# Holding back GpSimd's low part of the context until VectorE has split eight maxima

**Trace summary.** The page is one execution under the profiler, slowest core; times in us unless marked ns, Lnnn a source line. Parts: engine busy times, 40 slices in busy tenths (PEclk is TensorE's granted clock), DMA queues, the critical chain, the costliest instruction groups (busy, mean ns, idle before and its releaser), DMA issues.

```text
span 965.4 us, 17228 instructions
## 1 busy us (share of the span) xinstructions
PE 902.7 (94%) x6250; PEld 746.5 (77%) x6250; DVE 485.9 (50%) x799; ACT 244.7 (25%) x453; POOL 236.2 (24%) x365
## 2 busy tenths in 40 slices
PE   3878898989897899999999999999999999999998
PEld 2757777777775678888888888878888888888887
DVE  6766878787875545555555555543332111212111
ACT  3645666666665310000000000112211001000000
POOL 6444555455533203101001100311103002100000
PEclk9899999999999899999999999999999999999999
DMA  7459666666570181001000100110101001000000
GB/s 186 116 162 230 172 161 166 160 166 161 149 199 14 49 280 52 22 22 34 31 22 22 43 22 22 65 34 33 44 22 66 22 1 44 0 0 0 27 22 27
DMA packets 43798, 74.10 MB, mean 77 GB/s; under 512 B 12378, under 2 KB 33962, under 8 KB 43762
## 3 DMA queue, kind: packets, MB, share of 16 engines
q1 hardware_dynamic: 43762, 73.61, 27.8%
HBM read 56.41 MB, written 17.01 MB: 76 GB/s over the span
## 4 chain that ended last, share of the span: by engine, by line
PE 83%; DVE 9%; DMA 2%; issue 2%; ACT 1%; POOL 1%; SPq 1%; DVEq 0%; ACTq 0%
PE banks L308 41%; PE banks L1511 32%; DVE maxima L969 3%; PE banks L1207 3%; PE banks L1230 2%; PE banks L1248 2%; DVE max_parts L976 2%; PE banks L1493 1%; DMA w_f<-in_wv 1%; DMA k_stack<-k_dram 1%; DVE x_norm L1000 1%; PE banks L1259 1%; ACT xt_parts L777 0%; DVE max_parts L981 0%; PE banks L1287 0%
## 5 line engine op out<-in xcount | busy, mean ns | idle before, releaser
L308 PE MATMUL banks<-w_parts,xt_parts 128*128 128x512 f32 x1344 | 305.9, 389 | 0.0
L308 PEld LDWEIGHTS banks<-w_parts,xt_parts 128*128 128x128 f32 x1344 | 251.9, 188 | 53.8 <-issue 1.1
L1511 PE MATMUL banks<-w_parts,h_high 128*128 (+1 forms) x896 | 240.8, 390 | 1.6 <-DVE h_low L1127 1.6
L1096 DVE SCALAR_TENSOR_TENSOR acc<-banks,gates,acc 128x512 f32<-128x512 f32 x196 | 147.2, 751 | 119.4 <-PE banks L308 119.4
L1511 PEld LDWEIGHTS banks<-w_parts,h_high 128*128 128x128 f32 x896 | 167.2, 188 | 35.9 <-DVE h_low L1127 1.8
L592 POOL TENSOR_TENSOR w_parts<-w_raw,w_parts 128x1024 fp32r<-128x1024 f32 (+1 forms) x32 | 76.4, 2393 | 416.2 <-ACT w_parts L731 416.2
L1121 DVE SCALAR_TENSOR_TENSOR y<-banks,gates,y 128x256 f32<-128x256 f32 x112 | 54.2, 484 | 235.7 <-PE banks L1511 231.4
L1511 PE MATMUL banks<-w_parts,h_low 128*128 (+1 forms) x448 | 138.0, 389 | 0.0
L969 DVE TENSOR_REDUCE maxima<-banks 112x2 f32<-112x750 f32 x128 | 117.6, 934 | 26.4 <-PE banks L1207 23.7
L731 ACT ACTIVATE w_parts<-w_raw 128x1024 fp32r<-128x1024 f32 (+1 forms) x32 | 33.6, 1058 | 354.5 <-PE banks L308 261.1
L694 ACT ACTIVATE probs<-banks 128x448 f32<-128x448 f32 x192 | 100.1, 544 | 20.9 <-PE banks L1230 18.7
(11 more groups left out here) (112 smaller groups left out, 757.6 us busy)
## 6 DMA issues: line engine op xcount, KB each, us to landing
w_raw<-in_w SPq DMA_DIRECT2D x32, 512.0 KB, 3.3
k_dram<-k_parts SPq DMA_DIRECT2D x16, 576.0 KB, 3.1
k_stack<-k_dram SPq DMA_DIRECT2D x32, 288.0 KB, 3.8
k_stack<-k_dram SPq DMA_DIRECT2D x32, 192.0 KB, 4.1
c_raw<-in_ctx_t SPq DMA_DIRECT2D x16, 375.0 KB, 3.8
k_stack<-k_dram SPq DMA_DIRECT2D x32, 96.0 KB, 4.4
b_rows<-gate_dram SPq DMA_DIRECT2D x12, 256.0 KB, 5.0
q_dram<-q_parts SPq DMA_DIRECT2D x16, 168.0 KB, 4.5
```

The costliest lines, as they stand in the source:

```text
L308: last = pe.matmul(out_ap, left(a, k), right(b, k), start=(n == 0), stop=(n == 3 * tiles - 1))
L1096: dve.scalar_tensor_tensor(out=acc[:, t, 512 * s:512 * s + 512], in0=banks[:, t % NB1, :], scalar=gate_col, in1=base[:, 512 * s:512 * s + ...
L1511: last = pe.matmul(banks[:, t % 2, :], h_part[a][:, t, 2 * c + k, :], w, start=(n == 0), stop=(n == 3 * OT - 1))
```

**Starting point.**

| what | value |
|---|---|
| time, median of 3 (lowest to highest) | 966.83 us (965.15 to 969.55) |
| the profiled execution's own time; its span in the profile | 967.49 us; 965.4 us |
| mean granted TensorE clock over the span | 0.988 of full speed |
| busy: TensorE matmul / weight load | 902.7 us (94%) / 746.5 us (77%) |
| busy: VectorE / ScalarE / GpSimd | 485.9 / 244.7 / 236.2 us |
| chain of waits that ended last: TensorE / VectorE / DMA | 83% / 9% / 2% |
| `c_low` (L580), 16 times | 29.0 us, mean 1.81 us |

**Computes.**

```python
def _L0_xattn_ref(q, kv, w_q, b_q, w_kv, b_kv, w_out, b_out):
    ...
    qp = (q @ w_q + b_q).reshape(B, Nq, H, D).transpose(0, 2, 1, 3)
    kvp = (kv @ w_kv + b_kv).reshape(B, Nkv, 2, H, D).transpose(2, 0, 3, 1, 4)
    kp, vp = (kvp[0], kvp[1])
    attn = jnp.einsum('bhqd,bhkd->bhqk', qp, kp) * SCALE
    attn = jax.nn.softmax(attn, axis=-1)
    out = jnp.einsum('bhqk,bhkd->bhqd', attn, vp)
    ...
    return out @ w_out + b_out
...
x = x + _L0_xattn_ref(_layernorm(x, axis=-1), ctx_1024, ...)      # x (16, 112, 256), ctx_1024 (16, 375, 256)
x = x + _L0_ffn_ref(_layernorm(x, axis=-1), ...)                  # 8 experts, 256 -> 1024 -> 256
```

**Patch.** GpSimd's `c_low` of batch b needs one more condition, for batches 4 to 15: that VectorE has done the split of the first eight maxima of batch b-2. That is the split made in the same step of the pipeline, as `2 * b - 3 = 2 * (b - 2) + 1`. All else is as before.

```diff
             def context_low(b):
                 need(pool, c_high_done, b.times(1, 1))
+                if b.exists_from(EARLY + 1):
+                    need(pool, m2_done, b.times(2, -3))
                 pool.tensor_tensor(c_low[:, b.slot], c_raw[:, b.slot], c_high[:, b.slot], ALU.subtract)\
                     .then_inc(c_low_done, 1)
```

**Estimate beforehand.** TensorE was taken to pace the batch loop, busy 14.56 of 16 us a batch. Eleven waits of 1.22 us (13.4 us) plus perhaps 0.4 us took 966.8 us to 953 us, range 950.5 to 957.5 us.

**Outcome.** The kernel now needs 1.4% less time.

| kernel | time, median (lowest to highest) | ratio to before, 95% interval |
|---|---|---|
| before | 967.33 us (965.15 to 969.55) | |
| the change | 954.42 us (951.10 to 955.64) | 0.9857 [0.9833, 0.9881] |
| the change, on another chip | 955.20 us (952.27 to 955.52), before there 966.52 us | 0.9882 [0.9865, 0.9899] |

The kernel became 11 to 13 us faster. The profiled execution of the change took 955.64 us, with a span of 953.6 us, and was the slowest of its four. VectorE is busy for 467.8 us in place of 485.9 us, with the same 799 instructions; TensorE's matmuls take 901.2 us in place of 902.7 us.

What follows compares the result with a forecast made beforehand.

Steps and rivals of the forecast that it cites:

- The cast is blocked, not slow: Batch loop, VectorE's cast of 112x8 maxima: its 1.66 us was read as blocked by c_low; 0.19 us without a long GpSimd operation.
- The rival named in the prediction: Cast slow by itself: c_low ends at 201.8 us, key projection waits 0 to 1 us a batch, about 973 us; slower: 0.02.
- VectorE's operations with an operand in PSUM aren't held: Batch loop, where the delayed c_low runs: VectorE's operations there read PSUM, and no stall was expected from them.
- c_low ends before the key projection needs it: Batch loop: c_low runs from about 198.6 to 200.4 us, the key projection starts at 200.76 us, 0.36 us to spare.
- The saving a step, 1.22 us: Batch loop, TensorE's wait before the transpose: eleven steps at 1.22 us each, 13.4 us in all.
- The keys' loads come earlier with the transpose: Batch loop: loads of the keys are triggered behind the transpose and move earlier with it; no cost was counted.
- The 0.4 us from the step before the loop: Step ahead of the batch loop: perhaps 0.4 us more saved, added to the loop's 13.4 us.
- a sum of 13.8 us: Whole kernel: total saving forecast, taken from 966.8 us to give 953 us.

**Why the prediction was right.**

**Main cause.** GpSimd's c_low, the low part of the context (1.78 us, all operands in SBUF), began 0.06 to 0.17 us before VectorE's cast of 112x8 maxima in ten steps of the batch loop and held it until c_low ended, and TensorE stood 1.24 us in a step, 12.2 us in the ten, before the transpose that needs the maxima. The change lets the cast and the subtraction go first: the cast fell from 1.66 to 0.17 us, the wait went, and a step of the batch loop fell from 16.08 to 14.67 us. The kernel went from 967.33 to 954.42 us, ratio 0.9857 [0.9833, 0.9881].

**The cast is blocked, not slow: right, and shown.** With only half of c_low computed at its old place (0.99 us), the cast took 0.87 us, TensorE waited 0.45 us, and the kernel took 958.01 us in place of 966.52 us: cast, wait and c_low each shrank by 0.79 us. The rival named in the prediction, a cast slow for a cause of its own and a time of about 973 us, is refuted by that and by the 0.17 us after the change. Its price wasn't worked out from rows either: by the prediction's own figures c_low would have ended at 201.8 us, 0.2 us before the key projection at 202.00 us, which adds nothing.

**Who starts first decides, and the subtraction can be held too: shown.** The profile before already held one such case, in the last step with c_low. Timeline of VectorE and GpSimd in the kernel before:

```profile
262.22 0.17 DVE L976 CAST max_parts<-maxima 112x8 bf16<-112x8 f32 x1
262.31 1.78 POOL L580 TENSOR_TENSOR c_low<-c_raw,c_high 128x752 fp32r<-128x752 f32 x1 [0.73 <-ACT c_high L685]
262.43 1.69 DVE L981 TENSOR_TENSOR max_parts<-maxima,max_parts 112x8 bf16<-112x8 f32 x1
```

The cast slipped in ahead of c_low and took 0.17 us; the subtraction came behind it and took 1.69 us. With VectorE's ot_low put between the two and c_low released by the cast, the subtraction took 1.30 to 1.49 us in the twelve steps, in place of 0.16 us, and the kernel 971.92 us against 956.26 us with c_low released by the subtraction. Nor is it c_low alone that holds. Ahead of the loop in the kernel before, a cast of maxima started at 75.69 us, while another GpSimd subtraction (k_rest, 74.61 to 76.23 us) ran, and took 0.57 us, until 0.03 us behind its end.

In the Trainium skill, "SBUF — State Buffer", section "Who interferes with whom", the pair of ports that VectorE shares with GpSimd is an exclusive lock for a whole instruction; casts in a two-port mode want it, and so do operations with two SBUF inputs beside a GpSimd operation that reads SBUF, and the one that issues first keeps it. All these rows agree with that: the held cast took 1.66 us and the held subtraction 1.69 us, each 0.17 us where it came first. Which mode the cast runs in no row shows.

**VectorE's operations with an operand in PSUM aren't held: right.** In the change the reduction of scores in PSUM started 0.14 us after c_low and took 0.93 us, as just before c_low. With ot_low between cast and subtraction, it started 0.02 us after c_low and took its plain 0.39 us, though it is a subtraction like the one that was held.

**c_low ends before the key projection needs it: right, with less to spare.** Forecast were 0.36 us; the trace after shows 0.21 us (193.40 to 193.61 us).

**The saving a step, 1.22 us: too small by 0.2 us.** The sum took eleven steps at 1.22 us, read from the idle time before the transpose, 1.24 us, which counts from the modelled end of the matmuls in front. Without the wait the transpose starts before that end: it follows the start of those matmuls by 0.60 us (191.13 to 191.73) where it was 2.03 us (198.09 to 200.12), so the wait was worth 1.43 us. Ten steps of 1.42 us and 1.1 us in the last, whose wait was 0.96 us, give 15.3 us and not 13.4 us. The start of those matmuls before, in the timeline of TensorE:

```profile
198.09 0.79 PE L1248 MATMUL banks<-probs,v_ones 128*32 128x112 f32 x24
```

**The keys' loads come earlier with the transpose: right, but not early enough in the first steps of the loop.** Their start follows the transpose by 1.4 us before and 1.5 us after (200.12 to 201.55 and 191.73 to 193.19 us), yet the prediction put the waits for them at nothing. In the first three steps TensorE waited for the keys 0.8 us before (0.65 and 0.16 us), 1.9 us in one profile of the change (0.66, 0.29 and 0.92 us) and 2.3 us in the other (1.56 and 0.69 us). Over eleven steps 14.0 us and 13.7 us arrived of the 15.3 us, so 1.3 and 1.7 us were given back, near the 1.1 and 1.4 us by which these waits grew.

**The 0.4 us from the step before the loop: not shown.** The wait of 0.38 us there went, but the loop then began at 93.81 and 92.39 us in the two profiles of the change against 93.61 us before, a spread larger than the term.

The two errors, a saving too small and waits put at nothing, work against each other. So it is in part luck that a sum of 13.8 us met a measured 12.9 us on one chip and 11.3 us on the other.

**What stays open.** The profiled execution of the change lost 3.1 us more in one step behind the loop, to a wait for the keys of 1.49 us and 3.4 us at half clock (265.7 to 269.1 us). A second profile of the change doesn't show it, nor does one with the experts' first loads moved two steps later (953.89 us, 0.9863 [0.9836, 0.9890]). What delayed those keys isn't settled, nor in how many executions it happens. Nor was it tried what in the first steps makes the keys late. That the shorter steps leave them less time is argued only; crowded transfers are another reading, as the DMA share read 1.14 from 92 to 96 us in the second profile of the change, and 1.10 before, against 0.67 in mid loop (190 to 206 us of the first profile). Where the last 1 to 2 us between the eleven steps and the medians went is open too.

**What to carry to other kernels.**

When an operation of a few elements lasts as long as an operation of GpSimd beside it, compare their starts and ends before its shape: here eight elements a partition took 1.66 us and ended 0.03 us behind c_low. Here it was enough to let the short operation on the critical path start first; a semaphore on the long one does it for nothing as long as the long one has slack, which has to be worked out with the shortened step (0.21 us were left). A wait read off TensorE's idle time can be too small, as the ends of its matmuls are modelled (1.24 us read, 1.43 us gained), and a shorter step leaves transfers less time: look for waits on them, too, before they are put at nothing.

**What the runs showed of the hardware that was not expected.**

- VectorE's subtraction, which waits for the cast in front of it, starts 0.03 us after the cast's end, while GpSimd, released by the same cast, starts 0.08 us after it (190.34 to 190.37 and 190.42 us). So GpSimd didn't part two short operations in a row here: with c_low released by the cast alone the kernel took 953.50 us, against 955.20 us with the full wait beside it.
- A wait of 1.49 us of TensorE, with work on both sides, was followed by its granted clock at half (1.2 GHz) from about 265.7 to 269.1 us; the 4 us stretches around it show 0.71 and 0.86. In another profile of the same kernel a wait of 1.56 us, until 94.16 us, was not: the granted clock stayed at 1.00 from 92 to 100 us.
- What a held operation loses follows what the GpSimd operation has left to run, not its own size. The cast of 112x8 elements took 1.66 us in place of 0.17 us where c_low had 1.63 us left, 1.49 us more. A cast of 128x752 elements (k_parts, at 27.89 us in the kernel before) took 2.23 us in place of 0.54 us where a GpSimd subtraction had 1.82 us left, 1.69 us more.
